# The expert stage's second product, with its operands exchanged and split in three passes

## What was changed

W2 is split into W2hi and W2lo and the hidden tile into hhi and hlo, as W1 and the rows were already. The second product (expert_columns) loads W2 and moves 512 activations, in three passes for each of four blocks, all into bank 6; the result comes out turned, 128 columns by 512 rows. VectorE copies it to SBUF (keep_columns), TensorE turns it back by four transposes into bank 7 (turn_back), and VectorE copies the rows out from there (keep_rows). The hidden tile h has one buffer for each block in place of two for the whole, hhi and hlo have two. The pipeline has one step of lag more.

```diff
@@ -131,7 +131,10 @@
         W2s = two("W2s", [P, FB * D])
         W1hi, W1lo = two("W1hi", [P, FF], F32R), two("W1lo", [P, FF], F32R)
         xhi, xlo = two("xhi", [P, G * P], F32R), two("xlo", [P, G * P], F32R)
-        h = two("h", [P, FB, G * P])
+        W2hi, W2lo = two("W2hi", [P, FB * D], F32R), two("W2lo", [P, FB * D], F32R)
+        h = [sb(f"h{i}", [P, G * P]) for i in range(FB)]
+        hhi, hlo = two("hhi", [P, FB, G * P], F32R), two("hlo", [P, FB, G * P], F32R)
+        oT = two("oT", [P, G * P])
         xg = two("xg", [P, G, D])
         eo = two("eo", [P, G, D])
 
@@ -234,7 +237,7 @@
         centred_ps = sem("centred_ps")
         centred_w = sem("centred_w")
         w_in = [sem(f"w_in{i}") for i in range(2)]
-        F = {n: sem("f_" + n) for n in """xgT_ps xhi xlo whi wlo h_ps h out_ps eo""".split()}
+        F = {n: sem("f_" + n) for n in """xgT_ps xhi xlo whi w2hi wlo w2lo h_ps h hhi hlo outT_ps oT out_ps eo""".split()}
         xg_in = [sem(f"xg_in{i}") for i in range(2 * G)]
         eo_stored = [sem(f"eo_stored{i}") for i in range(2)]
         e_in = [sem(f"e_in{i}") for i in range(4 * TPB)]
@@ -280,7 +283,8 @@
                 if t % 2 == 0:
                     half = t // 2 % 2
                     if t >= 4:
-                        sp.wait_ge(F["out_ps"], t - 2)
+                        sp.wait_ge(F["wlo"], t // 2 - 1)
+                        sp.wait_ge(F["w2lo"], t // 2 - 1)
                     sp.dma_start(W1s[half][:], w1[(t // 2)]).then_inc(w_in[half], 16)
                     sp.dma_start(W2s[half][:].rearrange("p (f d) -> p f d", f=FB), w2[(t // 2)])\
                         .then_inc(w_in[half], 16)
@@ -542,6 +546,9 @@
                     if t >= 4:
                         act.wait_ge(F["h_ps"], FB * (t - 2))
                     act.activation(W1hi[half][:], W1s[half][:], ACT.Copy).then_inc(F["whi"], 1)
+                    if t >= 4:
+                        act.wait_ge(F["outT_ps"], t - 2)
+                    act.activation(W2hi[half][:], W2s[half][:], ACT.Copy).then_inc(F["w2hi"], 1)
 
             def split_x(t):
                 i = t % 2
@@ -551,11 +558,16 @@
                 act.activation(xhi[i][:], bank[i], ACT.Copy).then_inc(F["xhi"], 1)
 
             def gelu(t):
+                i = t % 2
+                if t >= 2:
+                    act.wait_ge(F["outT_ps"], t - 1)
                 for f in range(FB):
                     act.wait_ge(F["h_ps"], FB * t + f + 1)
-                    if f == 0 and t >= 2:
-                        act.wait_ge(F["out_ps"], t - 1)
-                    act.activation(h[t % 2][:, f, :], bank[2 + f], ACT.Gelu).then_inc(F["h"], 1)
+                    if t >= 1:
+                        act.wait_ge(F["hlo"], FB * t - FB + f + 1)
+                    act.activation(h[f][:], bank[2 + f], ACT.Gelu).then_inc(F["h"], 1)
+                    act.wait_ge(F["h"], FB * t + f + 1)
+                    act.activation(hhi[i][:, f, :], h[f][:], ACT.Copy).then_inc(F["hhi"], 1)
 
             run_steps(NG, [
                 (split_weights, 0), (split_x, 0), (gelu, 1)])
@@ -851,6 +863,9 @@
                     dve.wait_ge(F["whi"], (t // 2) + 1)
                     dve.tensor_tensor(W1lo[half][:], W1s[half][:], W1hi[half][:].bitcast(F32), ALU.subtract)\
                         .then_inc(F["wlo"], 1)
+                    dve.wait_ge(F["w2hi"], (t // 2) + 1)
+                    dve.tensor_tensor(W2lo[half][:], W2s[half][:], W2hi[half][:].bitcast(F32), ALU.subtract)\
+                        .then_inc(F["w2lo"], 1)
 
             def rest_x(t):
                 i = t % 2
@@ -860,15 +875,29 @@
                 dve.tensor_tensor(xlo[i][:], bank[i], xhi[i][:].bitcast(F32), ALU.subtract)\
                     .then_inc(F["xlo"], 1)
 
+            def rest_hidden(t):
+                i = t % 2
+                for f in range(FB):
+                    dve.wait_ge(F["hhi"], FB * t + f + 1)
+                    dve.tensor_tensor(hlo[i][:, f, :], h[f][:], hhi[i][:, f, :].bitcast(F32), ALU.subtract)\
+                        .then_inc(F["hlo"], 1)
+
+            def keep_columns(t):
+                i = t % 2
+                dve.wait_ge(F["outT_ps"], t + 1)
+                if t >= 2:
+                    dve.wait_ge(F["out_ps"], t - 1)
+                dve.tensor_copy(oT[i][:], bank[6]).then_inc(F["oT"], 1)
+
             def keep_rows(t):
                 i = t % 2
                 dve.wait_ge(F["out_ps"], t + 1)
                 if t >= 2:
                     dve.wait_ge(eo_stored[i], 16 * (t // 2))
-                dve.tensor_copy(eo[i][:], bank[6 + i].rearrange("p (n d) -> p n d", n=G)).then_inc(F["eo"], 1)
+                dve.tensor_copy(eo[i][:], bank[7].rearrange("p (n d) -> p n d", n=G)).then_inc(F["eo"], 1)
 
             run_steps(NG, [
-                (rest_weights, 0), (rest_x, 0), (keep_rows, 2)])
+                (rest_weights, 0), (rest_x, 0), (keep_columns, 2), (rest_hidden, 1), (keep_rows, 3)])
 
             def maxima(t):
                 i = t % 2
@@ -1077,19 +1106,31 @@
                     pe.matmul(bank[2 + f], hi, xlo[i][:], start=False, stop=False)
                     pe.matmul(bank[2 + f], lo, xhi[i][:], start=False, stop=True).then_inc(F["h_ps"], 1)
 
-            def expert_rows(t):
+            def expert_columns(t):
                 i, half = t % 2, t // 2 % 2
-                pe.wait_ge(F["h"], FB * t + FB)
-                if t >= 2:
-                    pe.wait_ge(F["eo"], t - 1)
+                if t % 2 == 0:
+                    pe.wait_ge(F["w2lo"], t // 2 + 1)
+                if t >= 1:
+                    pe.wait_ge(F["oT"], t)
+                for f in range(FB):
+                    hi, lo = (w[half][:, f * D:(f + 1) * D] for w in (W2hi, W2lo))
+                    pe.wait_ge(F["hlo"], FB * t + f + 1)
+                    pe.matmul(bank[6], hi, hhi[i][:, f, :], start=(f == 0), stop=False)
+                    pe.matmul(bank[6], hi, hlo[i][:, f, :], start=False, stop=False)
+                    ins = pe.matmul(bank[6], lo, hhi[i][:, f, :], start=False, stop=(f == FB - 1))
+                ins.then_inc(F["outT_ps"], 1)
+
+            def turn_back(t):
+                i = t % 2
+                pe.wait_ge(F["oT"], t + 1)
+                if t >= 1:
+                    pe.wait_ge(F["eo"], t)
                 for n in range(G):
-                    for f in range(FB):
-                        ins = pe.matmul(bank[6 + i][:, n * D:(n + 1) * D], h[i][:, f, n * P:(n + 1) * P],
-                                        W2s[half][:, f * D:(f + 1) * D], start=(f == 0), stop=(f == FB - 1))
+                    ins = pe.transpose(bank[7][:, n * D:(n + 1) * D], oT[i][:, n * P:(n + 1) * P], ident[:])
                 ins.then_inc(F["out_ps"], 1)
 
             run_steps(NG, [
-                (hidden, 1), (turn_rows, 0), (expert_rows, 2)])
+                (hidden, 1), (turn_back, 3), (turn_rows, 0), (expert_columns, 2)])
 
             pe.wait_ge(C["heads"], 6)
             pe.wait_ge(F["eo"], NG)
```

## What the kernel has to compute

```python
perm = xf[rev]
chunks = perm.reshape(Ne, S // Ne, Ds)
h = jax.nn.gelu(jnp.einsum('ecd,edf->ecf', chunks, W1), approximate=False)   # W1: 8 x 128 x 512
eo = jnp.einsum('ecf,efd->ecd', h, W2).reshape(S, Ds)                        # W2: 8 x 512 x 128
out = jnp.zeros((N, Ds), dtype=x.dtype).at[rev].add(eo * sw[:, None])
```

## Where the time went without the edit

| | before |
|---|---|
| median of 3 executions | 408.1 us (406.65 to 409.48) |
| the profiled execution: its time / its span | 407.34 us / 405.6 us |
| TensorE (PE) busy | 343.5 us, 85% of the span |
| VectorE (DVE) busy | 246.0 us, 61% |
| ScalarE (ACT) busy | 232.7 us, 57% |
| GpSimd (POOL) busy | 232.9 us, 57% |
| 180 to 200 us, inside the expert stage: PE / DVE / ACT busy | 20.00 / 5.64 / 8.94 us |
| granted TensorE clock, 130 to 220 us | 1.00 of full speed |

### Profiler output for the unedited kernel

How to read it: one execution, slowest core, us unless ns; L and a number is a source line. 1 busy time by engine, 2 the same in 40 slices (tenths; PEclk the granted TensorE clock), 3 DMA queues, 4 the chain that set the end, 5 groups by cost and what they waited for, 6 DMA issues and landing times.

```text
span 405.6 us, 7622 instructions
## 1 busy us (share of the span) xinstructions
PE 343.5 (85%) x2436; PEld 311.6 (77%) x2436; DVE 246.0 (61%) x618; ACT 232.7 (57%) x725; POOL 232.9 (57%) x379
## 2 busy tenths in 40 slices
PE   3799999736479999999999236899999999999972
PEld 2689999515259999999999225799999998999961
DVE  2499998789212313231322017999999989999900
ACT  3479998550024425342535044688888888887750
POOL 6256763530576656565600287788888888874231
PEclk9999999955569999999999758999999999999988
DMA  4112111130011441443240111011111111110011
GB/s 146 35 29 76 57 53 40 40 116 2 26 53 52 144 126 56 142 145 117 68 144 26 65 45 34 27 35 34 33 48 40 40 40 44 53 44 21 15 40 39
DMA packets 15943, 24.23 MB, mean 60 GB/s; under 512 B 3488, under 2 KB 9632, under 8 KB 15904
## 3 DMA queue, kind: packets, MB, share of 16 engines
q1 hardware_dynamic: 11808, 15.35, 11.2%
q0 software_dynamic: 4096, 8.40, 8.0%
HBM read 15.34 MB, written 8.39 MB: 59 GB/s over the span
## 4 chain that ended last, share of the span: by engine, by line
PE 71%; POOL 9%; DVE 7%; issue 7%; ACT 2%; DMA 1%; POOLq 0%; DVEq 0%; ACTq 0%; SPq 0%
PE psum L1130 15%; PE psum L1087 14%; PE psum L1076 4%; PE psum L1078 4%; PE psum L1077 4%; PE psum L1112 3%; PE psum L966 3%; PE psum L999 2%; POOL e L405 2%; PE psum L1123 2%; PE psum L1189 2%; POOL rstd L353 2%; PE psum L1064 2%; PE psum L1149 2%; PE psum L1204 2%
## 5 line engine op out<-in xcount | busy, mean ns | idle before, releaser
L391 POOL DMA_INDIRECT xg<-xn_dram,SIDX x64 | 61.7, 964 | 56.8 <-PE psum L1064 21.4
L405 POOL DMA_INDIRECT e<-eo_dram,EIDX x64 | 62.6, 978 | 42.6 <-DMA eo_dram<-eo 25.6
L1130 PE MATMUL psum<-ident,p 128*128 128x128 f32 x512 | 64.9, 275 | 0.0
L1130 PEld LDWEIGHTS psum<-ident,p 128*128 128x128 f32 x512 | 58.5, 142 | 1.9 <-DVE p L900 0.2
L1087 PE MATMUL psum<-W2s,h 128*128 128x128 f32 x512 | 59.6, 275 | 0.0
L1087 PEld LDWEIGHTS psum<-W2s,h 128*128 128x128 f32 x512 | 58.4, 192 | 0.1
L934 DVE TENSOR_TENSOR p<-qn,psum 128x1024 f32<-128x1024 f32 x32 | 37.6, 1217 | 4.9 <-PE psum L1149 4.8
L551 ACT ACTIVATE xhi<-psum 128x512 fp32r<-128x512 f32 x16 | 9.4, 590 | 53.2 <-PE psum L1064 53.2
L900 DVE TENSOR_TENSOR p<-qke,psum 128x1024 f32<-128x1024 f32 x32 | 38.1, 1215 | 2.6 <-ACT qke L620 2.6
L558 ACT ACTIVATE h<-psum 128x512 f32<-128x512 f32 x64 | 33.3, 608 | 2.0 <-PE psum L1078 1.7
L860 DVE TENSOR_TENSOR xlo<-psum,xhi 128x512 fp32r<-128x512 f32 x16 | 11.0, 688 | 36.6 <-ACT xhi L551 36.6
(11 more groups left out here) (172 smaller groups left out, 887.9 us busy)
## 6 DMA issues: line engine op xcount, KB each, us to landing
eo_dram<-eo SPq DMA_DIRECT2D x16, 256.0 KB, 3.6
X<-x SPq DMA_DIRECT2D x16, 128.0 KB, 2.4
xn_dram<-xm SPq DMA_DIRECT2D x16, 128.0 KB, 1.7
W1s<-w SPq DMA_DIRECT2D x8, 256.0 KB, 2.9
W2s<-w SPq DMA_DIRECT2D x8, 256.0 KB, 3.3
out<-fin SPq DMA_DIRECT2D x16, 128.0 KB, 1.8
xg<-xn_dram,SIDX POOLq DMA_INDIRECT x64, 2.6
e<-eo_dram,EIDX POOLq DMA_INDIRECT x64, 2.6
```

The costliest lines, as they stand in the source:

```text
L391: pool.indirect_dma_start(xg[i][:, j, :], None, xn_dram, bass.IndirectOffsetOnAxis(ap=SIDX[:, t * G + j:t * G + j + 1], axis=0))\
L405: pool.indirect_dma_start(e[t % 4][:, n, c, :], None, eo_dram, bass.IndirectOffsetOnAxis(ap=EIDX[:, j:j + 1], axis=0))\
L1130: ins = pe.matmul(dst, part, ident[:], start=(j == 0), stop=(j == len(parts) - 1), is_transpose=True)
```

## Forecast, written ahead of the run

The prediction took a loop of waits through VectorE's keep_rows, not TensorE, as the bound: 408.1 us before, plus 16 for 13 longer rounds and 7 for the drain, gives 431 us, range 425 to 437.

## Measured

Change in run time: +5.5%.

The changed kernel took 430.37 us (median of 5, 429.31 to 430.83), the kernel before 407.93 us beside it: the ratio is 1.055, with a 95% interval of 1.0521 to 1.058. The span of the profiled execution went from 405.6 to 428.1 us.

A forecast was written before the change was run, and what follows sets the result against it.

The forecast's parts named there:

- The loop that it named: Expert stage: turn_back waits for VectorE's keep_rows, last in its step and ahead of the next turn_rows; 8.0 us a group.
- TensorE's own saving: Expert stage: by TensorE's work alone a group takes 6.44 us, 0.33 less, or about 5 us over 16 groups.
- The length of the loop: Expert stage: one group's cycle of waits through keep_rows was put at 8.0 us, against 6.77 before.
- by ScalarE: Sum for one group: turns 0.9, split 0.59, Gelu and rounding about 4.8, remainder 0.7, keep_rows 0.7, hand-overs 0.3: 8.0 us.
- by VectorE alone: Sum for one group: 3.7 us until the second product, then six operations of 0.7 in order; the same 8.0 us.
- its six operations: VectorE's work after waiting for the second product in each group, done in order, put at 0.7 us each.
- the four pairs: ScalarE's Gelu and rounding copy, four times a group, at 0.61 and 0.63 us less overlap: about 4.8 us.
- The two turns: TensorE's turn_back and turn_rows in each group, put at 0.9 us together.
- The hand-overs: Waits between engines in one group's cycle, put at some 0.3 us as the author's own estimate.
- The longer rounds: Steady rounds of the expert stage: 8.0 us a group against 6.77, costing 16 us over 13 rounds.
- The drain: End of the expert stage's pipeline: one step longer and in strict sequence, costing about 7 us more.
- The strongest way to the other side: Expert stage: keep_rows never holds turn_back, TensorE's 6.44 us rules, 5 us saved, extra step costs 2: 405 us; chance of faster 0.04.

## Afterwards

### Why the prediction was right, and where its terms were off

The main cause of the 22 us is the place of one copy in VectorE's list. The copy of the turned-back rows stood behind the four remainders of the hidden tile; the next turn back needs the bank that this copy empties, and the next turn of gathered rows stands behind the turn back. With that copy moved ahead, and nothing else changed, the kernel took 405.67 us, not 430.37; the kernel before took 407.0 us beside it. With the copy left in its place, but the two banks shared out so that it holds the next second product and no longer the turns, the round took 6.79 us and the kernel 416.45. All three do the same work, so it is not the added work that costs the time.

- The forecast was 431 us, and 430.37 was measured. The loop that it named, from the turn back round to this copy and to the next turn back, is the one in the trace: TensorE waited 1.12 us for that copy in each steady round and 19.9 us in all, where it had waited for nothing before in steady rounds.
- TensorE's own saving was put at 0.33 us a group (6.77 to 6.44). It is real: with the copy moved ahead, rounds took 6.46 us. In the changed kernel nothing of it is seen, since the loop is longer than TensorE's work.
- The length of the loop was put at 8.0 us, and it measured 7.77. It was added up in two ways, by ScalarE (the turns, the split of the gathered rows, four pairs of Gelu and rounding copy, the last remainder, the copy) and by VectorE alone (the wait for the second product, then keep_columns, four remainders and the copy). That both ways come to the same length was right: in one round the last rounding copy ended at 175.75 us, and VectorE, on its own list, reached the last remainder at about 175.8 (176.47 less 0.68). ScalarE's last rounding copy and VectorE's last two remainders of that round:

```profile
175.12 0.63 ACT L570 ACTIVATE hhi<-h 128x512 fp32r<-128x512 f32 x1
175.17 1.30 DVE L882 TENSOR_TENSOR hlo<-h,hhi 128x512 fp32r<-128x512 f32 x2
```

- Some terms of both ways were mis-sized. By VectorE, its six operations were put at 0.7 each: one lasts 0.69, but in a row they start 0.61 apart, and the six took 3.78 us, not 4.2; the wait before them was 3.85 us, not 3.7, and the copy let the turn back go 0.14 later. By ScalarE, the four pairs were put at 4.8, where the figures given for them (0.52 and 0.63) make 4.6; they measured 4.71. The two turns took 1.06, not 0.9. The hand-overs, put at 0.3 with no row behind it, came to 0.22, and the split and the last remainder took 0.1 less each.
- The longer rounds were thus put at 16 us, and cost 12.0 (twelve rounds, not thirteen, of 1.0 more, not 1.2). The drain, from the last turn of gathered rows to the last copied rows, was put at 7 us, and cost 8.3. Another 1.5 us behind the stage and 0.7 ahead of the rounds were in no term. The total came out closer than its parts, because these misses cancel; that is luck.
- The drain was called one step more in strict sequence. The step by itself is a small part: with the copy moved ahead the drain, with that step in it, was 1.2 us longer than before, and not 8.3. And TensorE's clock was left out: in the changed kernel TensorE sat idle for 3.88 us in the drain, and then nine passes ran about 0.43 us apart instead of 0.23, and four transposes took 1.09 instead of 0.63: 9 x 0.20 + 0.46, about 2.3 us.

```profile
234.67 0.39 PE L1120 MATMUL psum<-hhi,W2lo 128*128 128x512 f32 x1
238.94 1.09 PE L1129 MATMUL psum<-ident,oT 128*128 128x128 f32 x4 [3.88 <-DVE eo L897]
239.68 0.78 PE L1118 MATMUL psum<-hhi,W2hi 128*128 128x512 f32 x1
240.25 0.63 PE L1119 MATMUL psum<-hlo,W2hi 128*128 128x512 f32 x1
240.68 0.63 PE L1120 MATMUL psum<-hhi,W2lo 128*128 128x512 f32 x1
```

These lines are TensorE's timeline in the changed kernel. Starts 0.43 us apart after the idle time are the pace of the lower level, 1.2 GHz, against 0.23 at 2.4 GHz; the granted clock was 0.70 of full speed in the mean from 238.9 to 247.5 us. With the copy moved ahead TensorE's idle gaps in the drain were 0.8 us each, the passes stayed at 0.23, and the drain took 15.87 us, not 22.95.

- The strongest way to the other side was given as 405 us, if that copy never held the turn back. In the order as changed it did, in every steady round; with the copy moved ahead the kernel took 405.67 us.

### What to carry to other kernels

When a change adds a stage to a software pipeline of in-order engines, write down for each buffer that exists only once who empties it and where that stands in the emptying engine's list; then follow the wait through the next step until it closes, and add up the loop. A release that stands behind the step's longest work should be moved to where the engine waits anyway: here one moved entry was worth 25 us, with the same instructions. In this profile two things marked the loop: no engine was full (TensorE 17.19, VectorE 13.51 and ScalarE 15.54 of 20 us), and the copy that held TensorE for 19.9 us waited only 0.8 us for its own data.

And reckon what the change can give at best. Even with the loop cut, a round was only 0.3 us shorter than before, and the time of the whole kernel was the same within noise (405.67 against 407.0 us).

### What the hardware showed that was not expected

Plain float32 matmuls were not as dear against fp32r passes as one might reckon. In the kernel before, 32 matmuls with 128 moving columns took 3.57 us, 0.87 ns a column; an fp32r pass over 512 columns took 0.23 us, 0.45 ns a column, a ratio of 1.9. The shorter rows are not the reason: in a later stage of that kernel four float32 matmuls with 256 moving columns (line 1112) took 0.86 us at full clock, 0.84 ns a column. So three fp32r passes and a turn back saved 0.3 us of 6.77, not more. The Trainium skill, FP8 and Floating Point Precision, section "TensorE Precision Notes", speaks of four passes through the array for true FP32. Read as a price of four fp32r passes, that would be 1.8 ns a column, an estimate; the trace, with 0.84 to 0.87, doesn't agree, and the measurement decides.

The stage behind the experts, whose code is the same in all, took 1.2 to 1.5 us longer in all three kernels with the new product (from the last copied rows to the end: 179.13 us before, 180.65 in the changed kernel, 180.32 with the copy moved ahead, 180.63 with the banks shared out by group). In the changed kernel the granted clock was 0.50 in the first 20 us behind the stage and 0.67 and 0.84 in the next two stretches of 10 us; in the kernel before it was 0.59, 0.67, 0.89 and 1.00 in the four stretches of 10 us. TensorE had gaps in the drain of the new kernels, and none before. The two chains agree up to where they come back to TensorE, 18.8 us behind the stage, and at the last run of 18 transposes the changed kernel is 2.9 us late (161.0 us behind the stage, not 158.2). Of these it wins 1.4 back at the very end, where the kernel before had the lower clock: 0.79 in its last 15.6 us, against 0.88 in the last 14.1. That the clock makes up the whole 1.5 us is likely from these rows, but no run isolated it.
